# Rounding numbers of the first feed-forward made by ScalarE, VectorE's quantisation chains interleaved

### What does this kernel compute?

```python
def fp4_quant_dequant(x):
    scale = jnp.max(jnp.abs(xb), axis=-1, keepdims=True) / 6.0
    scale = jnp.maximum(scale, jnp.float32(1e-12))
    xn = xb / scale
    idx = jnp.searchsorted(_MID, jnp.abs(xn))      # nearest of 0, .5, 1, 1.5, 2, 3, 4, 6
    q = _GRID[idx] * jnp.sign(xn) * scale
...
gate = fp4_linear(x, w_gate)                       # I = 352
y = fp4_linear(x, w_up)
h = jax.nn.silu(gate) * y
return fp4_linear(h, w_down)

x = x + _L0_attn_ref(_layernorm(x, axis=-1), ...)
x = x + _L0_ffn_ref(_layernorm(x, axis=-1), ...)
x = x + _L1_attn_ref(_layernorm(x, axis=-1), ...)
x = x + _L1_ffn_ref(_layernorm(x, axis=-1), ...)
```

### Which lines change?

For x, and for h's first half, the rounding number is no longer made by a VectorE tensor_scalar (max, multiply) but by a ScalarE activation, Identity of `pw` times a step plus a constant. For h's second half the steps stay as they were. VectorE's order within a turn is now: scale x and take its exponent, first two steps of h's first half, add the rounding number of x, the rest of h's first half up to the exponent, make h's second half, add the rounding number of h's first half. ScalarE's list has the two new activations in fixed places: `rounder_x` behind the SiLU of the second half, `rounder_h` behind `keep_out(i - 1, 1)`.

```diff
--- before.py
+++ after.py
@@ -28,6 +28,7 @@
 NF = F1 // P
 NEG = -1e30
 MAGIC = 1.5 * 2.0 ** 22
+ROUNDER, ROUNDER_STEP = 1.0625 * 2.0 ** 22, 0.8125 * 2.0 ** 22
 TIE_DOWN = 1.0 - 2.0 ** -24
 
 
@@ -164,6 +165,23 @@
     ch.link(nc.vector.tensor_scalar(pw.bitcast(I32), y.bitcast(I32), 0x7F800000, None, ALU.bitwise_and))
     ch.link(nc.vector.tensor_scalar(mg, pw, 1.0, MAGIC, ALU.max, ALU.mult))
     return nc.vector.tensor_tensor(y, y, mg, ALU.add)
+
+
+def exponents(nc, ch, q):
+
+    ch.step(nc.vector.tensor_scalar(blocks(q.pw).bitcast(I32), blocks(q.y).bitcast(I32), 0x7F800000, None, ALU.bitwise_and))
+
+
+def rounder(nc, g, q):
+
+    return nc.scalar.activation(q.mg, q.pw, ACT.Identity, bias=g.rounder[:, 0:1], scale=ROUNDER_STEP)
+
+
+def add_rounder(nc, ch, q):
+
+    ch.n += 1
+    ch.wait()
+    return nc.vector.tensor_tensor(blocks(q.y), blocks(q.y), blocks(q.mg), ALU.add)
 
 
 def quantise(nc, ch, src, q):
@@ -458,7 +476,7 @@
                     keep_x(i + 1)
 
             nc.scalar.preload_act_table_set("natural_log_exp_and_others")
-            act.wait_ge(consts, 4)
+            act.wait_ge(consts, 5)
             keep_x(0)
             for n in range(2):
                 act.wait_ge(k_setup, 2 * n + 2)
@@ -509,10 +527,11 @@
                 ratio(i - 1, 1 - slot, 6)
 
             nc.gpsimd.memset(g.mhalf[:], -0.5).then_inc(consts, 1)
+            nc.gpsimd.memset(g.rounder[:], ROUNDER).then_inc(consts, 1)
             nc.gpsimd.memset(m1[:], -1.0).then_inc(consts, 1)
             nc.gpsimd.memset(eps_c[:], EPS_ATT).then_inc(consts, 1)
             nc.gpsimd.memset(lneps[:], float(np.log(EPS_ATT))).then_inc(consts, 1)
-            pool.wait_ge(consts, 4)
+            pool.wait_ge(consts, 5)
             factor(0)
             for r in (2, 5, 8):
 
@@ -1047,6 +1066,14 @@
                     act.wait_ge(up_ready, i * 2)
                 nc.scalar.activation(xqT[:, :], PS[:, 0, :], ACT.Copy).then_inc(xqT_ready, 1)
 
+            def rounder_x(i):
+                act.wait_ge(xq_steps, X1_STEPS - 1 + QSTEPS * (i - 1))
+                rounder(nc, g, q_x1 if i == 1 else q_x).then_inc(xq_steps, 1)
+
+            def rounder_h(i):
+                act.wait_ge(h_steps, (i * 2 + 1) * QSTEPS - 1)
+                rounder(nc, g, q_h[0]).then_inc(h_steps, 1)
+
             def silu(i, half):
                 act.wait_ge(gate_ready, i * 2 + half + 1)
                 if i > 0 or half > 0:
@@ -1074,8 +1101,10 @@
             def turn(i):
                 silu(i, 1)
                 if i > 0:
+                    rounder_x(i + 1)
                     keep_h(i - 1, 1)
                     keep_out(i - 1, 1)
+                rounder_h(i)
                 keep_xq(i + 1)
                 if i + 3 <= LAST:
                     keep_att(nc, g, act, i + 3)
@@ -1132,6 +1166,7 @@
 
 
             nc.scalar.preload_act_table_set("silu_and_others")
+            rounder_x(1)
             silu(0, 0)
             keep_att(nc, g, act, 2)
             for i in range(LAST - 2):
@@ -1208,18 +1243,22 @@
                 norm.wait()
                 dve.sem_inc(g.stats_ready, k1 - k0)
 
-            def quantise_x(i):
-                ch = Steps(dve, xq_steps, i - 2, QSTEPS)
-                ch.base += X1_STEPS
+            def x_chain(i):
+                ch = Steps(dve, xq_steps, max(i - 2, 0), QSTEPS if i > 1 else X1_STEPS)
+                ch.base += X1_STEPS if i > 1 else 0
+                return ch
+
+            def scale_x(i):
+                ch = x_chain(i)
                 dve.wait_ge(xq_ready, i)
                 dve.wait_ge(xn_ready, i + 1)
-                quantise(nc, ch, xq[:, :, :].rearrange("p t (b k) -> p (t b) k", k=QB), q_x).then_inc(x_rounded, 1)
-                ch.end()
-
-            def quantise_second_x():
-
-                ch = Steps(dve, xq_steps, 0, X1_STEPS)
-                quantise_rounded(nc, ch, q_x1).then_inc(x_rounded, 1)
+                ch.link(quantise_scaled(nc, ch, xq[:, :, :].rearrange("p t (b k) -> p (t b) k", k=QB), q_x))
+                exponents(nc, ch, q_x)
+
+            def round_x(i):
+                ch = x_chain(i)
+                ch.n = ch.per - 1
+                add_rounder(nc, ch, q_x1 if i == 1 else q_x).then_inc(x_rounded, 1)
                 ch.end()
 
             def make_h(i, half):
@@ -1230,32 +1269,60 @@
                     dve.wait_ge(hq_turned, i * 2 + half - 1)
                 nc.vector.tensor_tensor(hh[:, half, :, :], sg[:, :, :], PS[:, 4:6, 0:I0], ALU.mult).then_inc(h_made, 1)
 
-            def quantise_h(i, half):
-                dve.wait_ge(h_made, i * 2 + half + 1)
+            def quantise_second_h(i):
+                dve.wait_ge(h_made, i * 2 + 2)
                 if i > 0:
 
-                    dve.wait_ge(hq_ready, i * 2 + half - 1)
-                ch = Steps(dve, h_steps, i * 2 + half, QSTEPS)
-                quantise(nc, ch, hh[:, half, :, :].rearrange("p j (b k) -> p (j b) k", k=QB), q_h[half]).then_inc(h_rounded, 1)
+                    dve.wait_ge(hq_ready, i * 2)
+                ch = Steps(dve, h_steps, i * 2 + 1, QSTEPS)
+                quantise(nc, ch, hh[:, 1, :, :].rearrange("p j (b k) -> p (j b) k", k=QB), q_h[1]).then_inc(h_rounded, 1)
                 ch.end()
 
+            def first_scale_h(i):
+                dve.wait_ge(h_made, i * 2 + 1)
+                if i > 0:
+
+                    dve.wait_ge(hq_ready, i * 2 - 1)
+                ch = Steps(dve, h_steps, i * 2, QSTEPS)
+                ch.link(nc.vector.tensor_reduce(q_h[0].am, hh[:, 0, :, :].rearrange("p j (b k) -> p (j b) k", k=QB), AX.X, ALU.max, apply_absolute_value=True))
+                ch.link(nc.vector.tensor_scalar(q_h[0].sc, q_h[0].am, 1.0 / 6.0, 1e-12, ALU.mult, ALU.max))
+                return ch
+
+            def scale_first_h(ch):
+                y = blocks(q_h[0].y)
+                ch.link(nc.vector.reciprocal(q_h[0].inv, q_h[0].sc))
+                ch.link(nc.vector.scalar_tensor_tensor(out=y, in0=hh[:, 0, :, :].rearrange("p j (b k) -> p (j b) k", k=QB), scalar=TIE_DOWN,
+                                                       in1=q_h[0].inv.unsqueeze(2).broadcast_to(list(y.shape)), op0=ALU.mult, op1=ALU.mult))
+                exponents(nc, ch, q_h[0])
+
+            def round_first_h(i):
+                ch = Steps(dve, h_steps, i * 2, QSTEPS)
+                ch.n = QSTEPS - 1
+                add_rounder(nc, ch, q_h[0]).then_inc(h_rounded, 1)
+                ch.end()
+
             norm = Steps(dve, final_steps)
-            quantise_second_x()
+            exponents(nc, x_chain(1), q_x1)
+            round_x(1)
             for i in range(NB):
                 make_h(i, 0)
                 if 0 < i < LAST:
-                    quantise_x(i + 1)
-                quantise_h(i, 0)
+                    scale_x(i + 1)
+                ch = first_scale_h(i)
+                if 0 < i < LAST:
+                    round_x(i + 1)
+                scale_first_h(ch)
                 make_h(i, 1)
+                round_first_h(i)
                 if i == LAST:
-                    quantise_h(i, 1)
+                    quantise_second_h(i)
                 if i + 2 <= LAST:
                     stats_x(i + 2)
                 if i > 0:
                     stats_out(i - 1)
                 aggregate(0 if i + 2 <= LAST else 1, 2 if i > 0 else 1)
                 if i < LAST:
-                    quantise_h(i, 1)
+                    quantise_second_h(i)
             stats_out(LAST)
             aggregate(1, 2)
 
@@ -2401,6 +2468,7 @@
         g.xs = sb("xs", [P, NT, D])
         g.xT = sb("xT", [P, S])
 
+        g.rounder = sb("rounder", [P, 1])
         g.st, g.mv, g.factor = sb("st", [P, 2, NT, 6]), sb("mv", [P, 2, NT, 2]), sb("factor", [P, 2, NT])
         g.fac1, g.vare, g.mhalf = (sb(n, [P, NT]) for n in ("fac1", "vare", "mhalf"))
         g.shift_b, g.vare_b = sb("shift_b", [P, 2, NT]), sb("vare_b", [P, 2, NT])
```

### What does the profiler show before the change?

One profiled execution on the slowest core, in us unless ns is written; L12 is line 12 of the kernel. 1 busy time (PEld: TensorE's weight loads), 2 busy tenths in 40 slices (PEclk: granted clock), 3 DMA queues, 4 the chain that ended last, 5 costly groups with the idle time before them and its releaser, 6 DMA issues. The chain is left out here.

```text
span 966.9 us, 18276 instructions
## 1 busy us (share of the span) xinstructions
PE 872.0 (90%) x6457; PEld 576.0 (60%) x6457; DVE 745.8 (77%) x1499; ACT 522.5 (54%) x772; POOL 456.1 (47%) x601
## 2 busy tenths in 40 slices
PE   6899999998878777589999999998979999999997
PEld 4766677775556545344444445453547767766775
DVE  6888888878899997888898988987665655655542
ACT  4666788779344544447777777768522223122220
POOL 4123223224556666426466666455454354355344
PEclk9999999999999999769999999999989999999999
DMA  9100000000000005755454445300000000000000
GB/s 295 58 12 12 11 11 0 11 12 0 5 1 12 1 12 103 140 113 113 93 122 107 107 84 107 78 3 15 12 0 22 1 22 22 22 0 22 11 12 11
DMA packets 35638, 43.34 MB, mean 45 GB/s; under 512 B 4825, under 2 KB 27769, under 8 KB 35569
## 3 DMA queue, kind: packets, MB, share of 16 engines
q1 hardware_dynamic: 35569, 42.43, 18.4%
HBM read 21.21 MB, written 15.07 MB: 38 GB/s over the span
## 5 line engine op out<-in xcount | busy, mean ns | idle before, releaser
L1814 ACT ACTIVATE PT<-PS 128x1024 f32<-128x1024 f32 x160 | 162.7, 1023 | 59.6 <-PE PS L1597 59.3
L1871 POOL TENSOR_SCALAR_AFFINE_SELECT PT<-PT 128x256 f32<-128x256 f32 (+1 forms) x224 | 96.9, 449 | 117.2 <-ACT PT L1814 115.4
L2287 POOL TENSOR_TENSOR PRE_sb<-PRE_sb,VA 128x512 f32<-128x512 f32 x64 | 82.2, 1285 | 135.2 <-DVE PRE_sb L2355 135.1
L2253 ACT ACTIVATE sg_d<-PS 128x512 f32<-128x512 f32 x64 | 38.2, 597 | 162.7 <-PE PS L1335 162.7
L2355 DVE TENSOR_TENSOR PRE_sb<-sg_d,PS 128x512 f32<-128x512 f32 x64 | 43.9, 687 | 88.1 <-ACT sg_d L2253 87.4
L446 ACT ACTIVATE E<-PS,m 128x512 f32<-128x512 f32 x128 | 85.8, 688 | 35.8 <-PE PS L332 27.9
L1911 DVE TENSOR_REDUCE negm<-PS 128x2 f32<-128x1024 f32 x64 | 77.9, 1222 | 14.9 <-PE PS L1586 14.0
L1612 PE MATMUL PS<-PT,VA 128*32 128x512 f32 (+3 forms) x1024 | 88.6, 441 | 0.7 <-POOL PT L1871 0.7
L1582 PE MATMUL PS<-kS,qS 48*128 48x384 bf16 (+3 forms) x512 | 74.3, 314 | 11.6 <-DVE halves L2045 4.1
L491 POOL TENSOR_SCALAR Qs<-Qs 128x1024 f32<-128x1024 f32 x32 | 35.1, 1098 | 91.5 <-ACT Qs L427 91.5
L1914 DVE TENSOR_REDUCE negm<-PS 128x2 f32<-128x768 f32 x64 | 61.2, 956 | 9.9 <-PE PS L1586 8.6
(11 more groups left out here) (324 smaller groups left out, 2298.5 us busy)
## 6 DMA issues: line engine op xcount, KB each, us to landing
qk_rows<-parts SPq DMA_DIRECT2D x32, 192.0 KB, 2.8
qS<-qk_rows SPq DMA_DIRECT2D x32, 192.0 KB, 4.5
kS<-qk_rows SPq DMA_DIRECT2D x32, 192.0 KB, 4.7
xs_sb<-XN_sb SPq DMA_DIRECT2D x20, 256.0 KB, 2.3
qk_rows<-parts SPq DMA_DIRECT2D x32, 128.0 KB, 2.8
X_sb<-in_x_dram SPq DMA_DIRECT2D x8, 256.0 KB, 6.8
qk_rows<-parts SPq DMA_DIRECT2D x32, 64.0 KB, 2.5
out_dram<-X_sb SPq DMA_DIRECT2D x8, 256.0 KB, 2.3
```

The costliest lines, as they stand in the source:

```text
L1814: nc.scalar.activation(PT[:, quad % 2, u, :], PS[:, b:b + 2, :].rearrange("p b n -> p (b n)"), ACT.Exp).then_inc(exp_ready, 1)
L1871: nc.gpsimd.affine_select(out=v, in_=v, pattern=[[0, 4 if u == 4 else 2], [1, P]], compare_op=ALU.is_ge, fill=0.0, base=0, channel_multipl ...
L2287: nc.gpsimd.tensor_tensor(acts[:, s, f, :], acts[:, s, f, :], W[:, slot, s, :], ALU.mult).then_inc(weighted, 1)
```

### What were the times without the change?

| what | value |
|---|---|
| median of 3 runs | 968.54 us |
| profiled execution: time, span | 968.88 us, 966.9 us |
| busy share over the span: PE, DVE, ACT, POOL | 90%, 77%, 54%, 47% |
| `ffn0` in the trace | first VectorE step 245.46 us, last VectorE step of the stage 387.45 us |
| one middle turn (286 to 303 us, 17.00 us): DVE, PE, POOL, ACT busy | 16.13, 13.07, 10.73, 8.28 us |
| `make_h` (L1231) of two turns on end, first half | starts at 297.85 us, the one before 17.0 us earlier |
| ScalarE copy of 128x512; SiLU of 128x704 | 0.60 us; 0.76 us |
| GpSimd's subtraction and scaling of x (L178, L179) | 1.27 and 1.06 us |
| the same of half of h | 1.68 and 1.39 us |
| last GpSimd work of the stage (L817) | 387.11 us, 2.26 us long; next stage's first VectorE work at 389.73 us |

### What was predicted before the run?

VectorE was taken to bound the feed-forward. Turns gain 5.3 us (4.25 middle, 1.4 turn 6, less 0.35 first), the last turn loses 4.1: net -1.2 us, about 967.4 us, range 965.4 to 971.6.

### Faster or slower?

Slower: a run takes 0.59% more time than it did.

The kernel became slower: 973.64 us median (972.41 to 975.39, 6 runs) against 968.37 us (967.53 to 969.74, 6 runs), a ratio of 1.0059 with a 95% interval of 1.0042 to 1.0076 (the ratio is taken over all runs and is not quite that of the two medians). The profiled execution took 974.07 us with a span of 972.1 us.

The account below looks back on a forecast made before the run.

Parts of the forecast that it names:

- gain of 5.3 us in the turns: Feed-forward turns before the last: VectorE loses rounding steps of x and h's first half, so the last turn starts 5.3 us earlier.
- loss of 4.1 us in the last turn: Last turn: h's rounding number stands behind a copy ending at 376.19 us, so VectorE's add starts 4.1 us late.
- five middle turns 0.85 us each: Middle turns: two VectorE steps (0.43, 0.53 us) go, but the add waits for ScalarE's copy; about 0.85 us each, 4.25 in all.
- turn 6 1.4 us: Turn 6: about 1.4 us more gained, since its rounding step takes 1.36 us beside GpSimd's work.
- the first turn a loss of 0.35 us: First turn: loses 0.35 us because the new ScalarE activation stands ahead of the first SiLU.
- VectorE bounds a turn and all else follows it: Feed-forward middle turns: VectorE is busy 16.1 of 17.0 us and everything else follows it.
- The strongest way to the other side: Middle turns: exponent of h's first half waits some 0.9 us behind GpSimd's second operation, gain gone, 971.4 us; no separate chance.

### Why was the prediction wrong?

**What was forecast.** A gain of 5.3 us in the turns of the feed-forward stage, a loss of 4.1 us in the last turn, together 967.4 us (965.4 to 971.6). Measured were 973.64 us against 968.37 us. The stage was forecast to shrink by 1.2 us and grew by 7.81. Of these 9.0 us, 5.1 are the gain of the turns, which did not come, 3.4 are TensorE's clock behind the late add, for which the sum had no term, and 0.5 is a last-turn wait longer than forecast. The main cause of the slowdown is the last turn: ScalarE makes h's rounding number there only behind a copy that waits for a whole down projection. VectorE idles 4.67 us for it, the whole chain behind it comes 4.4 us late, and in this turn TensorE, short of work, runs near the lower clock, which costs 3.4 us more. With that one activation moved ahead of the copies the kernel took 970.06 us, a ratio of 1.0007 to the old kernel beside it (969.12 us). With the new way of the last turn's first half of h (that activation in its late place, VectorE's add behind the making of the second half) as the only change of the old kernel's turns it took 977.23 us, a ratio of 1.0080.

**Where the last turn's loss was right.** VectorE's add of h's first half was forecast 4.1 us late within the last turn. Counted from the making of h's first half it came 376.45 - 365.62 = 10.83 us into the turn, where it had been at 372.87 - 366.63 = 6.24 us: 4.59 us late. Most of the extra 0.5 us is a down projection ahead of the copy that already ran slow (1.30 instead of 0.83 us). Counted from the stage's start the add came at 376.45 - 244.63 = 131.82 us, where it had been at 372.87 - 245.46 = 127.41 us: 4.41 us late. All that follows hung on it, as forecast.

**Where it fell short: the clock.** The sum took the chain behind the add at the durations of before. From the add to the next stage it took 389.73 - 372.87 = 16.86 us before and 396.71 - 376.45 = 20.26 us after, 3.40 us more. TensorE's granted clock averaged 0.57 from 374 to 394 us, near the 1.2 GHz level (0.96 in the last turn before): the transposes took 1.54 us for 0.87, the projection 2.07 us for 1.13. With 36 transposes that nothing reads put into the changed kernel's long gap the wait stayed, the clock held for most of the stretch (0.91 from 374 to 394 us), the stage was 2.7 us shorter and the kernel took 970.16 us. The long wait is not the only thing that lowers it. In the changed kernel it fell at about 374 us, just ahead of the long gap and after one of 1.42 us; with the rounding number moved ahead it fell there too, and the stage still took 148.88 us. With 31 such transposes in the waits of that kernel the stage took 143.72 us and the kernel 967.91 us, a ratio of 0.9991 (0.9976 to 1.0006). So the clock took 148.88 - 143.72 = 5.16 us of that stage. What brings it down at one time and not at another stays open. In the old kernel with the last turn's part alone the clock held until the long gap and fell in it. By the Trainium skill, TensorE: Matmul & The Clock Gate, HAM oscillation, a long wait in which the array stands idle makes the work after it start at the lower clock; the trace of that last kernel agrees with this, with matmuls of 0.83 us ahead of 5.38 us idle and transposes of 1.54 us for 0.87 behind it.

**Where it was wrong: the gain of the turns.** The forecast gave the five middle turns 0.85 us each, 4.25 us in all, turn 6 1.4 us, and the first turn a loss of 0.35 us. Measured from one making of h's first half to the next, turns 1 to 5 took 348.85 - 263.03 = 85.82 us before and 347.74 - 263.18 = 84.56 us after, a gain of 1.26 us. Turns 1 and 5 gained 0.89 us each, as forecast; turns 2, 3 and 4 took 17.30, 16.93 and 17.29 us for 17.0, and lost 0.5 us between them. Turn 6 took 17.88 us instead of 17.78: it waited 1.10 us for the norm and 1.37 us for the rounding number, and the add then took 1.73 us instead of 0.89 beside GpSimd. The stretch ahead of turn 1 lost 0.98 us (18.55 against 17.57). 0.32 us of it was there when h's first half was first made, as forecast (0.35). The rest came behind that: VectorE's add now stands behind a step that had to wait 1.27 us for TensorE, so the step saved ahead of it was worth nothing. Net: 0.18 us, not 5.3.

**What the middle turns ran into.** The forecast held that VectorE bounds a turn and all else follows it. It was true of the old turns of 17.0 us and of the changed kernel's turn 5, which took 16.11 us; in its other turns VectorE waited for a norm. The norm of x after next goes from VectorE's statistics through GpSimd's three small steps and ScalarE to VectorE's next chain, and in a middle turn of the old kernel it was ready at 297.80 us, 0.85 us ahead of its use at 298.65 us. VectorE's saved time moved its fast steps of h's second half onto GpSimd's steps: in the turn from 280.11 us GpSimd's power step of the norm ends at 296.05 us, 0.04 us after VectorE's exponent step (295.48 to 296.01), and its next step at 296.62, 0.05 us after VectorE's rounding step (296.04 to 296.57). They took 1.98, 0.50 and 0.73 us instead of 1.65, 0.20 and 0.20, 1.16 us more (the starts of the steps behind them moved as much), and VectorE waited 1.1 to 1.5 us for the norm in five of six turns (1.03 us in one, before the change). The changed kernel's own turn 4 is the exception: there the steps took 1.65, 0.20 and 0.24 us, the wait was gone, and the next turn took 16.11 us. The stretched steps were what set the pace: from x's first quantising step to the next x's it took 282.47 to 299.40 us, 16.93 us, which without the 1.16 us would be some 15.8, less than the 16.1 of the turn that did not wait (an estimate). With the last turn's activation moved ahead and two reductions of the same length in place of the two fast steps GpSimd's steps were back at 1.65, 0.21 and 0.20 us, and turns 2 to 4 took 16.2 to 16.5 us.

The Trainium skill, SBUF — State Buffer, Who interferes with whom, says that VectorE and GpSimd share one pair of ports, that a VectorE tensor_scalar can hold the pair and blocks GpSimd meanwhile, and that a VectorE step with two inputs in SBUF contends with a GpSimd step that reads SBUF. The traces agree, also for the add: GpSimd's third step ends at 297.55 us, 0.06 us after VectorE's add of two SBUF operands. The same section says that whoever issues first gets the pair for the whole instruction. The measurement differs for the power step: it started 1.41 us ahead of VectorE's exponent step, and was the one that became longer, 1.98 instead of 1.65 us.

**The strongest way to the other side.** The forecast named one way to 971.4 us: that VectorE's exponent step of h's first half would start behind GpSimd's second operation on x and wait some 0.9 us for it in every middle turn. That is the same contention looked at from one end only. The exponent step took 0.53 us in each of turns 1 to 6, so it did not happen, but only just: it started 0.12 to 0.14 us ahead of GpSimd's second operation on x, which then took 1.31 instead of 1.06 us. That it fell on this side was luck: the forecast had put it within 0.15 us of the one start or the other. What happened is the reverse, GpSimd's norm steps made to wait by VectorE, half a turn later. The time of 971.4 us was nearer than the forecast, but for another reason; and with the 4.25 us of the middle turns gone the forecast's own sum gives 971.6 us.

**What stays open.** Of the 7.81 us by which the stage grew, 5.3 show in the median. The rest lies outside the stage, with the same instructions: in the profile what comes ahead of it is 0.8 us shorter and what follows it 1.8 us. Behind the stage a single place makes up for all of that and more. There the old kernel ran eleven matmuls in a row at 0.63 us each, from 710.8 us on, that take 0.40 us at the higher clock, and VectorE waited 5.67 us behind them. The changed kernel ran about half of them slow and waited 3.25 us. From 700 to 720 us the granted clock was 0.83 before and 0.91 after. Whether the change has any hand in that was not tried; with the last turn's part alone the clock there was 1.00 and from 720 to 740 us 0.92.

### What carries over to other kernels?

When a step moves to an engine with a fixed list, look up, for every variant of the turn and the last one above all, what that engine waits for just ahead of the new entry; a place that is free in a middle turn can stand behind a whole projection in the last. A wait on the path to TensorE costs its own length, and a stretch where TensorE is short of work can cost as much again by its clock: both belong in the sum. And when an engine's share is cut, redraw the second-longest loop with the new offsets, for the saved time can shift its fast steps onto whatever shares their port.

### What did the runs show of the hardware?

- A GpSimd step of 8 elements a partition can be held by VectorE although it started first: GpSimd's power began at 294.07 us, VectorE's exponent step at 295.48 us took its normal 0.53 us, and the power ended at 296.05 us, 1.98 us long instead of 1.65. With reductions in place of VectorE's fast steps it took 1.65 us again.
- TensorE's clock also fell without a long gap: with the rounding number made ahead its last gaps before the fall were 1.43 and 0.27 us, and it then stayed at 0.50 from 374 to 390 us with 13.6 us of its 16 us busy at that pace. 31 short transposes in the waits kept it at 0.98. With the same two gaps, 1.42 and 0.27 us, the kernel with the reductions kept the full clock until 377 us, so these gaps alone do not say when it falls. The granted clock of the kernel with the rounding number made ahead, over the whole program, ranged from 0.968 (970.5 us) to 0.979 (967.7 us) in 10 runs.
- One kernel's time moves with its clock: in 26 runs the kernel before took 965.56 us at a mean granted clock of 0.979 and 970.8 to 970.9 us at 0.971 to 0.973. A difference below some 2 us needs many runs, or the lengths of the turns.
